# A decoder layer on one core: the first query/key product moved to the front of the set-up, and the cross-attention projection in bf16 with three weight parts

### What does this kernel compute?

```python
x = layernorm(x + self_attention(x))       # per token: 16 heads mix with 16 heads, 16 wide
x = layernorm(x + cross_attention(x, ctx)) # 64 keys per batch entry; int8 fake-quantised
x = layernorm(x + mixture(x))              # 16 experts, top 4, plus a shared expert
```

### What was edited?

Two things are changed.

The first query/key product becomes the first work of PE. For that, the biases must be in place early: they are loaded as rows of 16 values on 65 partitions, split there, sent as three parts to a small DRAM tensor `bias_parts`, and read back from it into the three rows of `bias3`. SP loads `wqkv` and tile 0 ahead of `wqp` and `col`. POOL fills the ones and `bias3` first, and its `zeros` fill and its wait for the weights move behind tile 0's products. ACT copies the query/key product out before the transposed weights.

The cross-attention's projection takes `oint_t` in bf16 (integers up to 127, exact) and the weights as three bf16 parts, `wp_parts`, which DVE splits at the end of the set-up: six bf16 products in place of two f32 ones.

The diff, cut to its core:

```diff
+        bias_dram = nc.dram_tensor("bias_parts", (BIASES // HEAD_D, 3, HEAD_D), BF16).ap()
+        wp_parts = sb("wp_parts", [P, 3, KC, DIM], BF16)
-        oint_t = sb("oint_t", [P, KC, P])
+        oint_t = sb("oint_t", [P, KC, P], BF16)
...
+        BIAS_ROWS, V_ROW = BIASES // HEAD_D, 2 * DIM // HEAD_D
+        bias, bias_rest = spare[0:BIAS_ROWS, 0:HEAD_D], spare[0:BIAS_ROWS, HEAD_D:2 * HEAD_D]
+        bias_part = prod[0:BIAS_ROWS, 0, 0:3 * HEAD_D // 2].bitcast(BF16).rearrange("p (k n) -> p k n", k=3)
...
# SP
+            bias_rows(0, a["bqk"])
             sp.dma_start(bias_v, a["bv_self"]).then_inc(S["bias_in"], 16)
+            bias_rows(V_ROW + 1, a["bout"])
+            bias_rows(V_ROW + 1 + DIM // HEAD_D, a["bv"])
             sp.dma_start(wqkv[:], a["wqkv"]).then_inc(S["wqkv_in"], 16)
             load_tile(Tile(0, 0))
+            sp.wait_ge(S["bias_lo"], 1)
+            sp.wait_ge(S["fill_step"], 1)
+            sp.dma_start(bias_dram, bias_part).then_inc(S["bias_in"], 16)
+            sp.dma_start(wqp[:], a["wqp"]).then_inc(S["wqp_in"], 16)
+            sp.wait_ge(S["bias_in"], 80)
+            sp.dma_start(bias3[0:3, :].rearrange("k (p n) -> k p n", n=HEAD_D), bias_dram.rearrange("p k n -> k p n"))\
+                .then_inc(S["bias3_in"], 16)
+            sp.dma_start(col[:], a["bq_bk"]).then_inc(S["wqp_in"], 16)
...
-            for k in range(3):
-                sp.dma_start(bias3[k:k + 1, :], bias_part[0:1, k, :]).then_inc(S["bias3_in"], 16)
# PE, ahead of the transposes
+            pe.wait_ge(S["fill_step"], 1)
+            pe.wait_ge(S["wqkv_in"], 16)
+            pe.wait_ge(S["bias3_in"], 16)
+            qk_product(Tile(0, 0))
# PE, in the loop
-                    product(ps_c, DIM, oint_t, wp_t, S["oint_t_sb"], S["proj_mm"], c)
+                    pe.wait_ge(S["oint_t_sb"], c.n + 1)
+                    for k in range(KC):
+                        for part in range(3):
+                            last = mm(ps_c[:, 0:DIM], oint_t[:, k], wp_parts[:, part, k],
+                                      start=(k == 0 and part == 0), stop=(k == KC - 1 and part == 2))
+                    last.then_inc(S["proj_mm"], 1)
# POOL, first step of the loop, behind tile 0's products
+                if i == 0:
+                    g.memset(zeros[:], 0.0).then_inc(S["zero_ready"], 1)
+                    pool.wait_ge(S["weights_in"], 16 * N_WEIGHTS)
# DVE, behind wp_t
+            for part in range(3):
+                v.tensor_copy(wp_parts[:, part], wp_t[:]).then_inc(S["wp_step"], 1)
+                dve.wait_ge(S["wp_step"], 2 * part + 1)
+                if part < 2:
+                    v.tensor_tensor(wp_t[:], wp_t[:], wp_parts[:, part], ALU.subtract).then_inc(S["wp_step"], 1)
+                    dve.wait_ge(S["wp_step"], 2 * part + 2)
```

More of the change, by code:

```diff
@@ L259, in decoder @@
         wqp_r = flat_k[:, 1024:2048].rearrange("p (w o d) -> p w o d", w=2, o=KC)
-        bias, bias_rest = spare[0:1, 0:BIASES], spare[0:1, BIASES:2 * BIASES]
-        bias_v = spare[0:1, 2 * BIASES:2 * BIASES + DIM]
-        bias_part = prod[0:1, 0, 0:3 * BIASES // 2].bitcast(BF16).rearrange("p (k n) -> p k n", k=3)
+        assert BIASES % HEAD_D == 0 and 2 * DIM == 32 * HEAD_D
+        BIAS_ROWS, V_ROW = BIASES // HEAD_D, 2 * DIM // HEAD_D
+        bias, bias_rest = spare[0:BIAS_ROWS, 0:HEAD_D], spare[0:BIAS_ROWS, HEAD_D:2 * HEAD_D]
+        bias_v = spare[V_ROW:V_ROW + 1, 2 * HEAD_D:2 * HEAD_D + DIM]
+        bias_part = prod[0:BIAS_ROWS, 0, 0:3 * HEAD_D // 2].bitcast(BF16).rearrange("p (k n) -> p k n", k=3)
         entry_wide = c_prob[:, 0:4 * P].rearrange("p (w c n) -> p w c n", w=2, c=2)
@@ L385, in load_tile, with bias_rows @@
                 sp.dma_start(x_in[:, t.slot], a["x"][rows, :]).then_inc(x_loaded[t.slot], 16)
-            sp.dma_start(bias[0:1, 0:2 * DIM], a["bqk"]).then_inc(S["bias_in"], 16)
+            def bias_rows(at, src):
+                rows = src.rearrange("o (p n) -> (o p) n", n=HEAD_D)
+                sp.dma_start(bias[at:at + rows.shape[0]], rows).then_inc(S["bias_in"], 16)
+            bias_rows(0, a["bqk"])
             sp.dma_start(bias_v, a["bv_self"]).then_inc(S["bias_in"], 16)
[L389 to L392, removed]
+            bias_rows(V_ROW + 1, a["bout"])
+            bias_rows(V_ROW + 1 + DIM // HEAD_D, a["bv"])
             sp.dma_start(wqkv[:], a["wqkv"]).then_inc(S["wqkv_in"], 16)
             load_tile(Tile(0, 0))
+            sp.wait_ge(S["bias_lo"], 1)
[6 more added lines that the diff above has]
+            sp.dma_start(col[:], a["bq_bk"]).then_inc(S["wqp_in"], 16)
             for to, n in ((wk_t, "wk_t"), (wv_t, "wv_t"), (wout, "wout"), (wg_t, "wg_t")):
@@ L683, in emit @@
                 if live(i, 3):
+                    if i == 3:
+                        pe.wait_ge(S["wp_step"], 5)
                     free(pe, S["exp_route"], c.n)
@@ L844, in _ @@
             qk_out(Tile(0, 0))
+            act.wait_ge(S["w_t_mm"], 1)
+            copy(wq_t[:].rearrange("p c o -> p (c o)"), ps_a[:, 0:256].bitcast(BF16)).then_inc(S["w_t_sb"], 1)
             act.wait_ge(S["kconst"], 2)
@@ L967, in _ @@
             g = nc.gpsimd
-            g.memset(zeros[:], 0.0).then_inc(S["zero_ready"], 1)
+            g.memset(ones_b[:], 1.0)
+            g.memset(bias3[:], 0.0).then_inc(S["fill_step"], 1)
             g.memset(ident[:], 0.0)
@@ L972, in _ @@
             g.memset(before[:], 1.0)
-            g.memset(ones_b[:], 1.0)
             g.memset(head_mask[:], 1.0)
@@ L1126, in _ @@
             dve.wait_ge(S["bias_in"], 64)
-            v.tensor_reduce(bias[:, 2 * DIM:QKV], bias_v.rearrange("p (d h) -> p d h", h=HEADS), axis=X, op=ALU.add)\
+            v.tensor_reduce(spare[V_ROW:V_ROW + 1, 0:HEAD_D], bias_v.rearrange("p (d h) -> p d h", h=HEADS), axis=X, op=ALU.add)\
                 .then_inc(S["setup_step"], 1)
```

21 lines of the change are left out of this document (6 added, 15 removed).

### What did one profiled run look like?

How to read it: one execution, slowest core, us unless ns; L and a number is a source line. 1 busy time by engine, 2 the same in 40 slices (tenths; PEclk the granted TensorE clock), 3 DMA queues, 4 the chain that set the end, 5 groups by cost and what they waited for, 6 DMA issues and landing times.

```text
span 1066.6 us, 25291 instructions
## 1 busy us (share of the span) xinstructions
PE 916.7 (86%) x6554; PEld 698.3 (65%) x6585; DVE 754.2 (71%) x2777; ACT 535.1 (50%) x1336; POOL 664.9 (62%) x794
## 2 busy tenths in 40 slices
PE   3689949999999999999997687999999999999900
PEld 1467738777777777777775475777777777777700
DVE  5588929898988989898898534556565556565553
ACT  0357637777777777777776222222222222222214
POOL 3754727787777778777774443666565656666643
PEclk9899969999999999999998588999999999999955
DMA  3041742212212122221321145565656665666576
GB/s 114 26 162 52 234 128 77 83 63 75 76 63 90 57 82 67 72 78 62 101 66 57 47 139 111 102 109 103 109 100 109 102 108 102 109 101 110 87 254 232
DMA packets 88199, 107.17 MB, mean 100 GB/s; under 512 B 10615, under 2 KB 78938, under 8 KB 87771
## 3 DMA queue, kind: packets, MB, share of 16 engines
q1 hardware_dynamic: 59939, 65.61, 20.9%
q0 software_dynamic: 26880, 36.32, 18.6%
q10 hardware_dynamic: 1296, 4.19, 1.0%
HBM read 52.57 MB, written 53.51 MB: 99 GB/s over the span
## 4 chain that ended last, share of the span: by engine, by line
PE 71%; DVE 9%; DMA 7%; ACT 5%; issue 3%; SPq 2%; POOL 1%; ACTq 0%; POOLq 0%; DVEq 0%
PE ps_a L761 11%; PE ps_qkv L750 8%; PE ps_score L750 8%; PE ps_qkv L491 5%; PE ps_c L590 4%; PE ps_a L691 4%; PE ps_qkv L562 4%; PE ps_kv L720 3%; PE ps_a L617 3%; PE ps_c L728 3%; PE ps_score L547 3%; PE ps_kv L513 3%; DMA out_rows<-k_blk 3%; PE ps_a L608 2%; DMA sum_rows<-base 2%
## 5 line engine op out<-in xcount | busy, mean ns | idle before, releaser
L1092 POOL DMA_INDIRECT sum_rows<-prod,sum_row x144 | 223.4, 1551 | 162.8 <-DVE sum_row L1528 118.4
L1036 POOL TENSOR_TENSOR prod<-qk 128x256 f32<-128x256 f32 (+3 forms) x128 | 192.8, 1538 | 15.3 <-ACT qk L793 15.3
L1044 POOL DMA_INDIRECT sorted_rows<-x,pos x128 | 126.6, 989 | 38.2 <-issue 37.3
L761 PE MATMUL ps_a<-w,c_prob_t 88*128 x576 | 148.2, 379 | 0.7 <-DVE c_prob_t L1520 0.7
L761 PEld LDWEIGHTS ps_a<-w,c_prob_t 88*128 88x128 f32 x576 | 108.7, 189 | 39.6 <-issue 10.4
L793 ACT ACTIVATE k_blk<-ps_kv 128x256 f32<-128x256 f32 x144 | 55.3, 384 | 119.1 <-PE ps_kv L720 119.1
L1217 DVE TENSOR_REDUCE ps_qkv<-prod 128x16 f32<-128x256 f32 (+3 forms) x128 | 98.6, 816 | 11.4 <-POOL prod L1036 11.4
L750 PE MATMUL ps_qkv<-w,k_blk 128*128 x288 | 98.3, 464 | 0.0
L750 PE MATMUL ps_score<-w,k_blk 128*128 x288 | 97.8, 462 | 0.0
L819 ACT ACTIVATE k_blk<-ps_kv,k_bias_blk,k_scale_blk 128x128 f32<-128x128 f32 x256 | 95.4, 455 | 0.1
L1537 DVE TENSOR_SCALAR prod<-ps_a,hit_gate 128x256 f32<-128x256 f32 x144 | 69.6, 484 | 32.9 <-PE ps_a L761 31.6
(11 more groups left out here) (244 smaller groups left out, 2205.3 us busy)
## 6 DMA issues: line engine op xcount, KB each, us to landing
k_blk<-sorted_rows SPq DMA_DIRECT2D x144, 133.0 KB, 2.1
w<-in_w SPq DMA_DIRECT2D x3, 2816.0 KB
w<-sum_rows SPq DMA_DIRECT2D x14, 512.0 KB, 6.9
xt_in<-in_x_t SPq DMA_DIRECT2D x32, 128.0 KB, 2.4
ctx_in<-in_ctx_t SPq DMA_DIRECT2D x32, 128.0 KB
x_in<-in_x SPq DMA_DIRECT2D x32, 128.0 KB, 2.2
sum_rows<-x SPq DMA_DIRECT2D x32, 128.0 KB, 2.2
sum_rows<-base SPq DMA_DIRECT2D x28, 128.0 KB, 2.5
```

The costliest lines, as they stand in the source:

```text
L761: last = mm(ps_a[:, 0:DIM], hidden_t[0:HALF, (c - 1) % 2, j], w2[:, j, bass.ds(e_before * DIM, DIM)], start=(j == 0), stop=(j == 1))
L1036: last = g.tensor_tensor(products(t, r), q[:, 4 * r:4 * r + 4].unsqueeze(2).broadcast_to(shape), k[:, 0:m].unsqueeze(1).broadcast_to(shape ...
L1044: g.indirect_dma_start(out=sorted_dram, out_offset=bass.IndirectOffsetOnAxis(ap=pos[:, t.ring, j:j + 1], axis=0), in_=x2[:, t.ring], in_of ...
L1092: g.indirect_dma_start(out=sum_dram[c % SUMS], out_offset=bass.IndirectOffsetOnAxis(ap=sum_row[:, k:k + 1], axis=0), in_=down[:, k], in_of ...
```

### How fast was the old version?

| | |
|---|---|
| median of 3 runs | 1071.68 us (1069.28 to 1072.26) |
| the profiled execution | 1068.35 us, span 1066.6 us |
| busy: PE / DVE / POOL / ACT | 86% / 71% / 62% / 50% of the span |
| tile loop, about | 22 to 622 us |
| expert loop, about | 644 to 1015 us |

### Did it help?

About level: a run takes 0.35% less time than it did.

| | before | changed |
|---|---|---|
| median of 13 runs each, us | 1069.4 | 1066.19 |
| ratio, 95% interval | | 0.9965 [0.9951, 0.9979] |
| profiled execution (span), us | 1068.35 (1066.6) | 1064.15 (1062.4) |
| first query/key product starts | 21.71 | 10.31 |
| first score reduce starts | 32.79 | 27.63 |

The change is faster by 0.35%, 3.7 us (the two medians lie 3.2 apart). The forecast was 8.6 us. Read downwards, the table says where it went: 11.4 us are won at the first product, 5.16 are left at the first score reduce, 4.61 where `attn` starts, 3.24 where it reaches TensorE, 2.75 in the steady loop, 1.02 at its end; the last steps and what follows them add 2.0 again.

The account below looks back on a forecast made before the run. TensorE was read as holding 71% of the chain, but the loop's L608 as released by VectorE's L1257. Gains of 7.1 (set-up) + 0 (loop) + 1.5 (last steps) = 8.6 us gave 1071.7 - 8.6 = 1063.1, range 1057.0 to 1069.0.

Parts of the forecast that it names:

- the fourth: Set-up's end: weight parts take 2.6 us, VectorE is free at 25.7 and ends the set-up 7.1 us earlier.
- Bias split: Set-up: split 1.0 us, two DRAM trips of 3.0 us each, biases in place at 11.3 (bounds 9.3 to 19.1).
- The trips are slow: Rival, set-up: bias trips take 6.9 us each, only the last steps gain, 1070.9 us; chance 0.16.
- Slower than before: Rival, set-up: the trip back runs its 65 short runs one after another, 1079.3 at 0.25 us each; chance 0.04.
- First product: Set-up: TensorE starts the first query/key product at 11.4; tile 0's products are done at 22.5.
- What it is moved ahead of: Set-up: col lands at 11.6, weights rounded at 15.2, transposes 1.5 us later, wp_t done at 22.85.
- Carried through the stall: TensorE's 25.33 us stall from 122.53 moves with the loads, so the set-up's gain carries through unchanged.
- the stall ate nothing: Rival, loop: the 25.33 us stall ends at a fixed time, leaving only the last steps' gain, 1070.2; chance 0.06.
- Loop, 0: 28 loop steps: the projection is 0.21 us shorter but gains 0, since L608 waits for L1257; other bound 5.9.
- The loop pays too: Rival, loop: L608 waits for L590's end, so 28 steps are each 0.21 us shorter, 1057.2; chance 0.14.
- Last steps, 1.5: Projection in five steps where no L608 follows, at 71.22 and the last four: saves 1.5 us together.

Follow-up runs that it names:

- e4_zeros_first: The changed kernel with GpSimd's fill of zeros back ahead of tile 0's products; ratio to the kernel before 0.9947 [0.9928, 0.9966].
- e1_setup_only: The changed kernel with the projection back in f32 and no weight parts, so the set-up part alone; ratio to the kernel before 0.9966 [0.9950, 0.9982].
- e2_projection_only: The kernel before with only the bf16 projection and its weight parts added; ratio to the kernel before 0.9994 [0.9977, 1.0012].
- e12_copies_f32: The set-up part alone, f32 projection, with two col_wide copies ahead of GpSimd's products and no added wait; ratio to the kernel before 0.9893 [0.9867, 0.9919].

### Why was the prediction right or wrong?

The direction was right; the size was 0.43 of the forecast. That the time still lies between 1057.0 and 1069.0 is owed to the width of that range more than to the sum: its upper end is 0.4 below the 1069.4 that the kernel before has over 13 runs, and the forecast started from the 1071.68 of three. The step that failed is the fourth.

1. *Bias split: right, priced 1.0 too high.* The biases were in place at 10.31, forecast 11.3 (10.3 to 11.3 over ten profiles). The split ended 0.6 later than forecast, the two trips took 5.1 instead of 6.7. The trip back took 2.17 from issue (8.14) to the product's start. At 65 runs of 0.18 it would have been 11.7, so the rivals "The trips are slow" and "Slower than before" were far off; on how many engines it ran no row shows.
2. *First product: right.* GpSimd started 4.97 behind it (forecast 4.99) and was done at 21.24 (22.5).
3. *What it is moved ahead of.* I feared 1.5 us for the weights; `col` landed at 10.34 (forecast 11.6) and they were rounded at 13.90, as before (13.99).
4. *End of the set-up: this step failed.* It priced VectorE's operations by rows in which GpSimd was idle, and moved tile 0's products on top of them. From the transposes to the end of `wp_t` it took 7.21 before and 10.27 now, so `wp_t` came at 24.55 instead of 22.85. 7.1 us were forecast, 5.16 were there at the reduce. The next 0.55 went at ScalarE: `v_sum` came at 31.36, 1.66 later than forecast, about the room that the forecast gave it; but the room was reckoned to `attn`, and `prob`, which `attn` needs too, stands behind `v_sum` on ScalarE. That leaves 4.61 where `attn` starts. GpSimd's products of tile 1 held it for another 1.4: 3.24. Over tiles 1 to 3 it becomes the 2.75 of the loop. The fill of `zeros`, put at nothing with "GpSimd waits for tile 1" as its cover, held a copy for 0.9, which did not reach `attn` (e4_zeros_first). "VectorE, not GpSimd, now ends the set-up" is true of the reduce alone; e1_setup_only brings that 2.95 forward and `attn` stays.
5. *Carried through the stall: right.* The product behind the stall starts 2.75 earlier, as the one ahead of it, so the stall ate nothing.
6. *Loop, 0: right in its reason, wrong as a sum.* L619 is still released by VectorE's L1282, and steps with the projection at 1.03 (before) and 0.82 are both 16.92, so the rival "The loop pays too" is out. But the 0.21 moved GpSimd's stores 0.2 ahead of `o_round`, in e2_projection_only as well, to the edge of a wait: minus 1.7 us. Whether the 0.21 pays where L619 need not wait for L1282 was not tried.
7. *Last steps, 1.5: about right.* From the last product to L1338 61.40 instead of 62.68: 1.28; behind it 0.73 more, not followed up. From the last product to the first expert load the five profiles with bf16 and no added wait have 92.0 to 93.9, the three with f32 95.2 to 95.7. So the projection does pay about 2 us there, and the long steps take most of that back. The early step (71.22) gained nothing: 15.19 against 15.16.

Together 2.75 - 1.73 + 1.28 + 0.73 = 3.03 at the first expert load. The remaining 1.2 of the spans' difference lies in the expert passes, which vary by about as much between the profiles.

The Trainium skill (SBUF — State Buffer, "Who interferes with whom") has the rule behind step 4: a VectorE copy, cast or `tensor_scalar` in its 2-port mode shares a pair of SBUF ports with GpSimd, and whichever issues first holds it for the whole instruction; an operation with two SBUF inputs contends only with a GpSimd instruction that reads SBUF; a `tensor_reduce` on trn2 never does. The traces fit: three copies of 0.23 became 0.92, 1.17 and 2.32, and they end 0.08 or 0.09 behind the second and third product (17.21, 18.96) and the fill (22.16); `attn` took 1.87 instead of 0.49 beside products but 0.42 beside a store, the score reduce 3.01 beside products and without. Had the forecast held the copies until GpSimd's products end, it would have had `wp_t` at 22.5 + 0.89 + 0.72 + 0.69 = 24.8 (the products' end of its own sum, then the steps from the last copy's end as the rows of after show them) instead of 22.85; 24.55 was measured.

The trace of the kernel before had a sign of this. Of three casts of one shape in its set-up the first, beside two fills of GpSimd, took 2.16 us, the others 0.69 (the second is shown). Beside VectorE's later operations it was GpSimd that took longer: 1.30 for the select into `ident_b`, 0.29 in the changed kernel.

```profile
3.29 0.96 POOL L987 MEMSET bias<- 128x1040 bf16 x1
3.58 2.16 DVE L1132 CAST prod<-prod 1x1040 bf16<-1x1040 f32 x1
4.19 1.00 POOL L988 MEMSET v_blk<- 128x1088 f32 x1
...
7.04 0.69 DVE L1136 CAST prod<-prod 1x1040 bf16<-1x1040 f32 x1
```

### What carries over to other kernels?

When a change starts one engine earlier, list what other engines run in that stretch, and price their operations by rows in which the two already overlap; here three copies of 0.23 us took 4.4 together, and a product of 0.49 took 1.9. A result that is in time for its reader can still be late for what stands behind it in its own engine's queue, as `v_sum` was for `prob`. A product that shortens off the critical path can still cost: it moves its neighbours against each other, and a distance of 0.53 us to a wait that begins at 0.54 is not a margin. An added wait has to be read in the last steps of a loop as well as in the steady ones.

### What was not expected of the hardware?

- An indirect store on GpSimd (1.06 us) holds a VectorE `tensor_scalar` that starts 0.55 to 0.76 us behind its start, to the store's end; at 0.53 or less the same operation takes 0.34 or 0.35. At 0.54 both were seen: 0.34 at 414.85 in e12_copies_f32, 0.61 at 423.55 in the kernel before. In the last steps, where the store in question takes 0.96, it was held from 0.50 on (0.55 us at 603.99 in the changed kernel).
- The two rhythms are each stable: e4_zeros_first has nine `o_round` of 0.57 to 0.61 between 184 and 322 us, then five of about 0.34, one of 0.42, and eight long ones again. That a held `o_round` delays all behind it, the next one included, fits this; it was not tested by itself.
- In the three kernels with the longer wait the stall at 120 us is shorter: 32.90, 33.01 and 32.96 from product to product against 35.53 before. Why was not followed up.
